# Edge-count scatter spread over the first layer and the dense sum; the first layer in two overlapping halves

### What does this kernel compute?

```python
def _graph_conv(x, src, dst, ew, W_rel, b_rel, W_root):
    agg = jax.ops.segment_max(x[src] * ew[:, None], dst, num_segments=N)
    agg = jnp.where(jnp.isfinite(agg), agg, 0.0)
    return agg @ W_rel.T + b_rel + x @ W_root.T
# layer 0 (hidden width 512), ew = 1 / (pos[src] - pos[dst])
h = relu(_layernorm(_graph_conv(x, ..., Wrel1, brel1, Wroot1), g1, b1))
h = relu(_layernorm(_graph_conv(h, ..., Wrel2, brel2, Wroot2), g2, b2))
x = _layernorm(x + h @ Wcls.T + bcls)
# layer 1
x1, x2 = x @ W1.T + b1, x @ W2.T
x = _layernorm(x + (x1 - x2) * deg + segment_sum(x2[src], dst))
# layer 2
x = _layernorm(x + segment_sum(x[dst], src))
# layer 3: GATv2 attention over the edges, then a norm over the nodes
x = _layernorm(x + _L3_gnn_ref(x, edge_index, edge_attr_64, ...))
```

### What does the change do?

The scatter goes out in 52 blocks of 16 columns (`put_edges`), 36 of them in `first_layer` and the other 16 in `dense_sum`, and `first_layer` no longer waits for the writes at its end. Counts and places stay in tiles that outlive the first layer (`g.cnt`, `g.place`). `prepare` works out for every chunk of the matrix how many blocks it needs; `dense_sum` reads that into two registers and waits for them before each load. `first_layer` is cut in a front half (up to `h1T`) and a back half (from `h2`); a body works on the front of turn f and the back of turn f - 1, each with its own PSUM banks and semaphores. On VectorE the finite test takes three operations instead of six, and the copy of y into x goes to ScalarE. TensorE starts the dense sum's first tile when the first of seven parts of `x3` is made.

```diff
+                half = (NT - 1) // 2
+                link(v.tensor_scalar(need_i[:, 0:half], start_ps[:, 1:NT - 1:2], float(PUT * P - 1), None, ALU.add))
...
+                link(v.tensor_tensor(need_i[:, :], need_i[:, :], need_odd[:, :], ALU.subtract))
+                link(v.tensor_scalar(g.need[:, :, 0], need_i[:, :], 16 * PUT, None, ALU.mult))
+                link(v.tensor_scalar(g.need[:, :, 1], need_odd[:, :], 16 * PUT, None, ALU.mult))
...
+PUT = 16
+PUTS = -(-ET // PUT)
+PUT1 = 36
...
+def put_edges(p, g, b):
+
+    if b >= 2:
+        p.wait_ge(g.s_put[b % 2], 16 * PUT * (b // 2))
+    for c in range(b * PUT, (b + 1) * PUT):
+        p.indirect_dma_start(out=g.M.rearrange("d s -> (d s)").unsqueeze(1),
+                             out_offset=bass.IndirectOffsetOnAxis(ap=g.place[:, c:c + 1], axis=0),
+                             in_=g.cnt[:, c:c + 1], in_offset=None).then_inc(g.s_put[b % 2], 16)
...
+        def pipelined(eng, body):
+
+            body(0, None)
+            body(1, 0)
+            with eng.Fori(2, HALF_TILES) as it:
+                body(it, it - 1)
+            body(None, HALF_TILES - 1)
...
-                def body(it):
-                    for i in range(2):
-                        p.wait_ge(s_cv, (it * 2 + i + 1) * 4)
-                        p.sem_inc(s_go, 1)
-                        for k in range(HT):
-                            p.indirect_dma_start(out=g.M.rearrange("d s -> (d s)").unsqueeze(1),
-                                                 out_offset=bass.IndirectOffsetOnAxis(ap=place[:, i, k:k + 1], axis=0),
-                                                 in_=cnt[:, i, k:k + 1], in_offset=None).then_inc(s_put[i], 16)
-                turns(p, body, HALF_TILES)
+                for b in range(PUT1):
+                    p.wait_ge(s_cv, (b + 1) * 4)
+                    p.sem_inc(s_go, 1)
+                    put_edges(p, g, b)
...
-                for i in range(2):
-                    s.wait_ge(s_put[i], 16 * HT * HALF_TILES)
...
+                def body(f, b):
...
+                    if b is not None:
+                        roots(b, dve2, "var2", act2, 1)
+                        normal(b, dve2, "nm2", act2, 1)
+                    if f is not None:
+                        roots(f, dve1, "var1", act1, 0)
+                        normal(f, dve1, "nm1", act1, 0)
+                    if b is not None:
+                        affine(b, pe2, "h2T", act2, 1)
+                    if f is not None:
+                        affine(f, pe1, "h1T", act1, 0)
+                    if b is not None:
+                        roots(b, dve2, "vary", act2, 2)
...
+                        for j in J:
+                            s.activation(g.xflat[:, bass.ds((b * 2 + j) * F, F)], y[:, j, :], ACT.Copy).then_inc(act2.sem, 1)
...
+                def body(f, b):
+                    if f is not None:
+                        for j in J:
+                            act1.wait(t, f, "xs", j)
+                            t.transpose(small[j][:, XT], xs[:, j, :], g.ident[:, :]).then_inc(pe1.sem, 1)
+                    if b is not None:
+                        for j in J:
+                            if not (isinstance(b, int) and b == 0):
+                                act2.wait(t, b - 1, "n2", j)
+                            t.matmul(big[1][j][:, :], one, row2[:, :], start=True, stop=False)
+                            act1.wait(t, b, "h1T", j)
+                            for k in range(KD):
+                                ins = t.matmul(big[1][j][:, :], hT[0][:, j, k * P:(k + 1) * P], wroot2[:, k, :],
+                                               start=False, stop=k == KD - 1)
+                            ins.then_inc(pe2.sem, 1)
+                    if f is not None:
+                        for j in J:
+                            if not (isinstance(f, int) and f == 0):
+                                act1.wait(t, f - 1, "n1", j)
+                            t.matmul(big[0][j][:, :], one, row1[:, :], start=True, stop=False)
+                            act1.wait(t, f, "xT", j)
+                            t.matmul(big[0][j][:, :], xT[:, j, :], wroot1[:, :], start=False, stop=False)
+                            dve1.wait(t, f, "agg", j)
+                            t.matmul(big[0][j][:, :], agg[:, j, :], wrel1[:, :], start=False, stop=True).then_inc(pe1.sem, 1)
+                    if b is not None:
+                        transposed(b, act2, "n2", h[1], pe2)
+                    if f is not None:
+                        if b is not None:
+                            act2.wait(t, b, "h2T", 1)
+                        transposed(f, act1, "n1", h[0], pe1)
+                    if b is not None:
+                        for j in J:
+                            if not (isinstance(b, int) and b == 0):
+                                act2.wait(t, b - 1, "x2", j)
+                            t.matmul(small[j][:, 0:F], one, rowc[:, :], start=True, stop=False)
+                            act2.wait(t, b, "h2T", j)
+                            for k in range(KD):
+                                ins = t.matmul(small[j][:, 0:F], hT[1][:, j, k * P:(k + 1) * P], wcls[:, k, :],
+                                               start=False, stop=k == KD - 1)
+                            ins.then_inc(pe2.sem, 1)
+                        for j in J:
+                            dve2.wait(t, b, "y", j)
+                            t.transpose(small[j][:, YT], y[:, j, :], g.ident[:, :]).then_inc(pe2.sem, 1)
+                        for j in J:
+                            act2.wait(t, b, "yT", j)
+                            t.matmul(small[j][:, 0:2 * F], yT[:, j, :], w12[:, :, :].rearrange("p c f -> p (c f)"),
+                                     start=True, stop=True).then_inc(pe2.sem, 1)
+                pipelined(t, body)
...
-                                if not isinstance(it, int):
-
-                                    v.wait_ge(s_put[i], it * (16 * HT))
-                                at = bass.ds((it * 2 + i) * HT, HT)
-                                v.tensor_copy(cnt[:, i, :], cntf[:, :]).then_inc(s_cv, 1)
+                                at = bass.ds((f * 2 + i) * HT, HT)
+                                v.tensor_copy(g.cnt[:, at], cntf[:, :]).then_inc(s_cv, 1)
...
+                    if f is not None:
+                        if not (isinstance(f, int) and f == 0):
+                            pe1.wait(v, f - 1, "h1", 1)
+                        part = g.accT[:, bass.ds(f * 2 * P, 2 * P)]
+                        ch1.link(v.scalar_tensor_tensor(out=low[:, :, :].rearrange("p j n -> p (j n)"), in0=part, scalar=HALFBIG,
+                                                        in1=part, op0=ALU.is_lt, op1=ALU.mult))
+                        for j in J:
+                            v.scalar_tensor_tensor(out=agg[:, j, :], in0=low[:, j, :], scalar=-HALFBIG, in1=low[:, j, :],
+                                                   op0=ALU.is_gt, op1=ALU.mult).then_inc(dve1.sem, 1)
+                    count(8)
+                    if b is not None:
+                        for j in J:
+                            pe2.wait(v, b, "h2", j)
                             v.sem_inc(s_go, 1)
-                            stats(j, i, big[j][:, :])
+                            stats(ch2, dve2, j, 1, big[1][j][:, :])
                         count(2)
-                        scales(i, ("root1", "root2")[i])
-                        count((12, 9)[i])
...
-                turns(v, body, HALF_TILES)
+                    if f is not None:
+                        for j in J:
+                            pe1.wait(v, f, "h1", j)
+                            v.sem_inc(s_go, 1)
+                            stats(ch1, dve1, j, 0, big[0][j][:, :])
+                        count(2)
+                        scales(ch1, f, dve1, act1, 0, "root1")
+                    count(9)
+                    if b is not None:
...
+                            stats(ch2, dve2, j, 2, y[:, j, :])
+                        count(3)
+                        for j in J:
+                            act2.wait(v, b, "rooty", j)
+                            ch2.link(v.reciprocal(mv[:, 2, j, 1:2], root[:, 2, j:j + 1]))
+                            v.tensor_scalar(y[:, j, :], y[:, j, :], mv[:, 2, j, 0:1], mv[:, 2, j, 1:2],
+                                            ALU.subtract, ALU.mult).then_inc(dve2.sem, 1)
+                        count(6)
...
+                    else:
+                        count(9)
...
+            @block.gpsimd
+            def _(p):
+                for b in range(PUT1, PUTS):
+                    put_edges(p, g, b)
+
             @block.sync
             def _(s):
                 for c in range(CH + 1):
                     w = min(WC, NT - c * WC)
                     wait(s, s_pe, (c - 1) * WC)
+                    need = [s.value_load(g.need[0:1, c, i:i + 1], min_val=16 * PUT, max_val=16 * PUT * (PUTS // 2))
```

(191 more changed lines are left out.)

### What did one profiled run look like?

How to read it: one execution, slowest core, us unless ns; L and a number is a source line. 1 busy time by engine, 2 the same in 40 slices (tenths; PEclk the granted TensorE clock), 3 DMA queues, 4 the chain that set the end, 5 groups by cost and what they waited for, 6 DMA issues and landing times. The chain is left out here.

```text
span 5760.2 us, 89989 instructions
## 1 busy us (share of the span) xinstructions
PE 4064.8 (71%) x18050; PEld 2715.5 (47%) x18051; DVE 3452.3 (60%) x10054; ACT 1431.2 (25%) x3398; POOL 2872.9 (50%) x2883
## 2 busy tenths in 40 slices
PE   0477777776777777748997995989898883555531
PEld 0366666664333333324554653555555552444421
DVE  5788888886556655544332116554444446888846
ACT  0355555553222222210000002222222221000020
POOL 1577777773677777760000001777777770333300
PEclk9865555656676666768998995555555556999955
DMA  5577777775121111117876542666666662555520
GB/s 108 173 248 242 250 252 249 242 249 162 52 61 52 61 52 60 53 28 177 201 167 215 187 145 72 177 176 176 176 174 176 176 163 64 142 142 142 142 72 22
DMA packets 1060959, 846.72 MB, mean 147 GB/s; under 512 B 548416, under 2 KB 954543, under 8 KB 1047349
## 3 DMA queue, kind: packets, MB, share of 16 engines
q1 hardware_dynamic: 788384, 600.79, 34.9%
q0 software_dynamic: 98672, 176.74, 12.0%
q10 hardware_dynamic: 173844, 68.53, 4.9%
HBM read 604.67 MB, written 167.28 MB: 134 GB/s over the span
## 5 line engine op out<-in xcount | busy, mean ns | idle before, releaser
L2130 POOL DMA_INDIRECT ring<-xl_rows,idx x896 | 895.4, 999 | 1283.0 <-DVE idx L2209 1010.1
L1007 POOL DMA_INDIRECT edge_counts<-cntb,placeb x850 | 844.3, 993 | 363.7 <-issue 254.5
L403 POOL DMA_INDIRECT ringa<-x_sign_pos,idxa x880 | 872.3, 991 | 301.6 <-issue 294.9
L2202 PE MATMUL zps<-We,eaT 64*128 64x128 f32 x1792 | 710.8, 498 | 0.0
L2200 PE MATMUL zps<-xr,hotT 128*128 x2688 | 454.3, 301 | 146.8 <-ACT hotT L2182 86.3
L2556 PE MATMUL ops<-val,hot 128*128 128x200 f32 x1792 | 363.6, 346 | 263.5 <-DVE out L2575 138.7
L2202 PEld LDWEIGHTS zps<-We,eaT 64*128 64x128 f32 x1792 | 447.3, 309 | 164.3 <-issue 147.5
L2232 DVE TENSOR_TENSOR z<-zps,ring 128x512 f32<-128x512 f32 x224 | 155.0, 692 | 606.0 <-PE zps L2202 512.2
L488 PE MATMUL sela<-hota,endsa 128*128 128x128 f32 x1760 | 396.7, 396 | 132.0 <-ACT endsa L429 95.9
L2523 POOL TENSOR_TENSOR val<-rows,val 128x512 f32<-128x512 f32 x224 | 235.6, 1052 | 494.4 <-ACT val L2542 494.4
L2556 PEld LDWEIGHTS ops<-val,hot 128*128 128x128 f32 x1792 | 296.0, 190 | 330.9 <-DVE out L2575 205.4
(11 more groups left out here) (348 smaller groups left out, 6345.8 us busy)
## 6 DMA issues: line engine op xcount, KB each, us to landing
edge_counts<-zeroa SPq DMA_DIRECT2D x55, 1568.0 KB
matd<-edge_counts SPq DMA_DIRECT2D x12, 6272.0 KB
keyb<-edge_keys SPq DMA_DIRECT2D x50, 1216.0 KB
dstb<-dst_in_tile SPq DMA_DIRECT2D x112, 512.0 KB
xl_of_steps<-ring SPq DMA_DIRECT2D x224, 256.0 KB
rows<-xl_of_steps SPq DMA_DIRECT2D x224, 256.0 KB
reseta<-resets SPq DMA_DIRECT2D x110, 512.0 KB
dstba<-dst_in_tile_bf ACTq DMA_DIRECT2D x112, 256.0 KB
```

The lines of the kernel that those rows point to most:

```text
L403: p.indirect_dma_start(out=ring[:, k, :], out_offset=None, in_=table, in_offset=bass.IndirectOffsetOnAxis(ap=idx[:, k:k + 1], axis=0)).the ...
L1007: p.indirect_dma_start(out=g.M.rearrange("d s -> (d s)").unsqueeze(1), out_offset=bass.IndirectOffsetOnAxis(ap=place[:, i, k:k + 1], axis= ...
L2130: p.indirect_dma_start(out=ring[:, c, k, :], out_offset=None, in_=g.xl_rows[0:N, :], in_offset=bass.IndirectOffsetOnAxis(ap=idx[:, q * GS ...
L2202: ins = t.matmul(zk, eaT[:, c, k, :], g.We[:, :], start=False, stop=True)
```

### How fast was the old version?

| | us |
|---|---|
| time, median of 3 runs | 5764.78 |
| lowest and highest run | 5759.43, 5767.15 |
| span of the profiled execution | 5760.2 |
| GpSimd's scatters in the first layer, first to last start | 1447.5 to 2569.2 |
| TensorE's matmuls of the dense sum, first to last start | 2620.1 to 3018.7 |

### What did the forecast say?

It took GpSimd's scatters to bound the first layer before, and TensorE after. First layer -230, load starts +25, early first tile -8, preparation +2 sum to -211 us: 5550 us, range 5440 to 5640.

### What happened to the run time?

The edit saved 1.5% of the run time.

| | before | after |
|---|---|---|
| time, median, us | 5764.57 | 5677.01 |
| lowest and highest run | 5759.43, 5767.15 | 5667.08, 5688.96 |
| span of the profiled execution | 5760.2 | 5687.2 |
| start of the last sums of the first layer (`yb`) | 2541.8 | 2480.0 |
| first load of the dense sum | 2588.9 | 2487.8 |

The ratio is 0.985, 95% interval 0.9833 to 0.9866: faster, by 88 us or 1.5%, but 127 us later than forecast and above the range. The dense sum's first load comes 101.1 us earlier: 61.8 us are there at the last sums, 7.2 of them already at the first layer's start (its first copy of x at 1419.9 instead of 1427.1 us), and 39.3 us come from the stretch between the last sums and that load (47.1 us, now 7.8 us). From that load to the last matmul the dense sum takes 456.7 us instead of 429.8 us, so 27 us are given back in the profiled execution, the slowest of the four.

The account below looks back on a forecast made before the run.

Parts of the forecast that it names:

- the turn of the first layer: First layer, two node tiles: from 44.9 us to 35 us a turn; 25 turns save 247 us.
- the half turn that fills the pipeline: First layer: costs 17 us of the 247 us saved, which leaves 230 us.
- The wait that the prediction named: First layer, TensorE: the wait from the class matmul through the last norm to its transpose stays.
- set the pace: First layer before the change: GpSimd scatters 850 columns at 1.32 us each and is the bound.
- 109.2 us of GpSimd's waits: First layer before: 20 waits of GpSimd for VectorE's offsets, counted between 1447.5 and 2569.2 us.
- 25 us lost to slower starts of loads: Dense sum: each chunk's load start also waits for two register loads, perhaps 1 us a chunk.
- 8 us won by the first tile's early start: Dense sum: starting TensorE on the first part of x3 gives back some 8 us.
- The rival of small writes: Dense sum: scatter writes stretch each chunk from 16.3 to 27 us, +262 us; time about 5870 us; chance of slower 0.05.

Follow-up runs that it names:

- The spread alone: Kernel before with 36 scatter blocks in the first layer, 16 in the dense sum and its first tile started early, first layer's turn unchanged: 5715.03 us, ratio 0.9915.

### Why was the prediction wrong?

- **The step that failed is the turn of the first layer, forecast at 35 us as 30 us of TensorE's work and 5 us of waits.** It is 42.6 us. The work was sized right: 569.03 of 800 us, or 30.3 us a turn. The waits were not: 12.2 us a turn instead of 5. So the layer's last sums come 61.8 us earlier, not 230, and 7.2 of the 61.8 lie ahead of the layer, at its start; no run shows why. Of the 168 us between, 39.3 come back from the scatters' tail, which the sum had left out, and 10 are lost to the dense sum, 27 us longer where the forecast had 17. That is the miss of the profiled execution, some 139 us; it was 12 us slower than the median, which missed by 127. The 17 us forecast for the half turn that fills the pipeline do not show: from its first copy of x to its last sums the layer is 54.6 us shorter, and 25 turns shorter by 1.8 us make 45.
- **The main cause is TensorE's in-order chain: the overlap of the two halves removed two waits of 3.5 us on the layer norms and put one of 6.05 us in their place, and the wait at the turn's end grew from 2.3 to 3.0 us.** The front half's transposes share a PSUM bank with the back half's, and ScalarE reads that bank only after it has normalised the front half's h. With the front half's transposes put into the bank of its own matmul, and that alone changed, the turn fell to 38.3 us and the time from 5677 to 5575.5 us. The Trainium skill (TensorE: Matmul & The Clock Gate, section "The mechanism") says that matmuls start and end strictly in program order. The trace agrees for the starts: the bias matmul of the class layer needs nothing of the front half's h, yet it starts at 2020.0 us, behind the front half's transposes that had waited until 2018.2.
- **The 3.0 us at the turn's end, on the copies of the next x behind the last results, were not in the sum at all.** With those copies made ahead of the last norm, and the transposes behind them put into another bank, the turn is 39.3 us and the time 5591.4 us. This and the change of the front half's bank were not run together; if their 3.3 and 4.3 us add, the turn is some 35 us, as forecast (an estimate). The wait that the prediction named, from the class matmul to the last norm's transpose, is there with 3.1 us.
- **GpSimd did not set the pace before.** It issued almost without a gap, 34 scatters of 1.29 us in a turn of 44.4 us, and so looked like the bound. But no wait of another engine ended on a scatter. VectorE, the only engine that the program makes wait for scatters within the turns, waited for TensorE. Its three longest waits in 800 us of the turns before (us in total, times, longest):

```profile
DVE stb L1164 <- PE bigb L1104: 126.5, 35, 5.9
DVE stb L1164 <- PE bigb L1097: 110.4, 36, 5.7
DVE yb L1194 <- PE smallb L1115: 34.1, 36, 1.5
```

  TensorE had 32.0 us of work in a turn and 12.4 us of waits for ScalarE and VectorE, whose results are made from its own matmuls. With a third of the scatters moved to the dense sum and the first layer left as it was, GpSimd idled for 290.6 us at the layer's end and the turn stayed at 44.4 us, beside the scatters and without them. So the prediction took waits of the chain for room that fewer scatters would free. It also read 109.2 us of GpSimd's waits into the stretch of the scatters; 85.4 us of them lie before the first scatter.
- **What the 88 us are.** In the profiled execution the last matmul of the dense sum comes 74.2 us earlier: 61.8 us at the last sums, 39.3 us in the tail behind them, less the 26.9 us that the dense sum gives back. The median is 12 us below that execution; no profile shows in which stage. The spread alone is worth 54 us (5715.0 us), the two halves with all scatters left in the first layer 59 us (5709.7 us against 5768.9 us). Together that is more than 88: the profiles of both have the earlier start of the layer (8.7 and 4.4 us), both have the early start of the dense sum's first tile, and the kernel after has the longest of the stalled loads told of below.
- **The 2 us that a turn did lose came from TensorE's work, not from its waits.** This is read from the trace; no run varied it. The front half's matmuls followed a wait before and follow the back half's matmuls now: the granted clock was 0.50, or 1.2 GHz, in 8 us behind the wait before, and 1.00, or 2.4 GHz, in those of after. The bias matmul's mean fell from 1096 to 640 ns, while that of the second layer's root weights rose from 712 to 766 ns. The first row is of before, from 2280 us on, the second of after, from 2005 us on (stretch and its length; busy us of TensorE, its weight loads, VectorE, ScalarE and GpSimd; granted clock, DMA share, GB/s):

```profile
2280.00:2288.00 8.00, 7.76 (x10) 3.03 (x11) 2.74 (x12) 0.87 (x4) 5.87 (x7) 0.50 0.30 104
```

```profile
2005.00:2011.00 6.00, 6.00 (x13) 2.08 (x13) 5.03 (x22) 1.76 (x4) 4.59 (x5) 1.00 0.02 0
```

- **The dense sum was sized well as a sum: 17 us longer was the forecast, 6 to 27 us were measured.** Forecast were 25 us lost to slower starts of loads and 8 us won by the first tile's early start. Without scatters beside it the stage took 421.4 us, 8.4 us less than the 429.8 us of before; with them 435.8 to 456.7 us, a loss of 14 to 35 us. The mechanism was another one. The 25 us were 1 us for the register reads before each load; no run shows such a cost, and with the register reads but no scatters beside them most loads start 16.2 us apart, as before. What the scatters cost is in the main one load in each profiled kernel, of 24 to 42 us, where the median is 11.7 to 11.9 us and no other takes over 13.6. It is the 21st load each time, and it starts 1 to 3 us before the last scatter (2825.8 and 2826.5 us after). TensorE's waits for loads in the dense sum after, the longest 29.5 us, behind that load:

```profile
PE pss L1841 <- DMA mats<-edge_counts: 49.5, 3, 29.5
```

  Why that load stalls was not tried. The rival of small writes that stretch every chunk to 27 us did not come true.

### What carries over to other kernels?

An engine that issues without a gap need not be the bound: look for who waits for it. Here no wait of another engine ended on a scatter, and with fewer scatters the turn stayed as it was. Before giving a software pipeline its gain, walk through one turn of the in-order engine with the new order and look at each shared buffer: a bank used by both halves brings the wait back, and the other engine's order decides how long it is.

### What was not expected of the hardware?

- The stage ends some 20 us after the last scatter is issued, whether a queue waits for the writes (2569.2 to the first load at 2588.9 us, before) or none does (2528.7 to 2550.5 us, with all blocks in the first layer). The DMA is idle for most of it: its share is 0.00 from 2572 to 2588 us before. So the scatters that end a stage cost more than their own 1.29 us each; this is about half of the 39.3 us that the change saved behind the last sums.
- Scatters that keep the DMA 2% busy when they run alone cost the transposing loads beside them 14 to 35 us in 430, in the main in one long load each: the longest was 24.4, 26.1, 27.5 and 42.2 us in the four profiled kernels that have both, 11.9 and 12.8 us in the two that have the loads alone. That load is under way when the last scatter is issued, as the 20 us above begin there; whether the two have one cause was not tried.
